# Paired loads, float32r turns and a new order between two attention layers

## What was changed

q, k and v of heads 0 and 1 are loaded as pairs of 64 columns each, so that three loads go away; W is loaded later and turned in step 15. The second prep of head 1 is staged in `parts[0]` instead of `stage`. The turns of the preps take float32r operands, and those in the steady part stand in odd steps. In steps 0 to 3 ScalarE makes all copies to `pt`, later steps have a slightly other split. VectorE makes mask tile 13. For the last head VectorE adds the residual, and GpSimd adds the other 224 columns one head earlier. Two of the four x1 turns stand in step 63. The sum of `w_hl`'s parts by GpSimd is gone, as `v` is now two float32r matmuls with the identity that are added in PSUM. The orders and banks of the seam are new on all engines. The core of the diff:

```diff
-    PREP_STEPS = {1: (0, 1), 2: (11, 12)}
-    PREP_STEPS.update({h: (FIRST_STEP[h] - NB + 2, FIRST_STEP[h] - NB + 4) for h in range(3, HEADS)})
+    PREP_STEPS = {1: (0, 1), 2: (11, 13)}
+    PREP_STEPS.update({h: (FIRST_STEP[h] - NB + 3, FIRST_STEP[h] - NB + 5) for h in range(3, HEADS)})
+    W_STEP = 15
...
+        if k == W_STEP:
+            u.append(("w", k))
...
+    LAST_PE_ORDER = "V0 V1 V2 V3 T0 T1 T2 X0 T3 T4 T5 X1 T6 T7"
+
+
+    LAST_ACT_ORDER = "C0 C1 C2 C3 X0 C4 R0 C5 C6 C7 X1"
...
-    ACT_ORDER = "C0 C1 O0 C2 C3 C4 C5 E0 C6 C7 E1"
+    LAST_PE_ORDER = "V0 V1 V2 V3 T0 T1 T2 X0 T3 T4 T5 X1 T6 T7"
+
+
+    LAST_ACT_ORDER = "C0 C1 C2 C3 X0 C4 R0 C5 C6 C7 X1"
+
+
+    ACT_ORDER = "C0 C1 O0 C2 C3 C4 R0 C5 E0 C6 C7 E1"
...
-    DVE_UNITS = [(6, 7), (5, 6, 7), (6, 7), (6, 7), (5, 7), (5, 6, 7), (5, 6), (1, 6, 7)]
+    DVE_UNITS = [(6, 7), (5, 6, 7), (6, 7), (6,), (5, 7), (6,), (5, 6), (1, 6, 7)]
+
+    SCARCE = 4
 
     def by_dve(s, u):
-        return u in DVE_UNITS[s % len(DVE_UNITS)]
+        return s >= SCARCE and u in DVE_UNITS[s % len(DVE_UNITS)]
...
+        ident_r = sb("ident_r", [P, P], F32R)
...
-            raw = [[sb0(f"raw_{n}{b}", [P, NT, HD]) for n in "qkv"] for b in range(2)]
+            raw_pair = [sb0(f"raw_{n}", [P, NT, 2, HD]) for n in "qkv"]
+            raw = [[t[:, :, b, :] for t in raw_pair] for b in range(2)]
...
-        DVE_MASKS = tuple(range(8)) + (NT - 1,)
-        POOL_MASKS = tuple(range(8, NT - 1))
+        DVE_MASKS = tuple(range(8)) + (NT - 3, NT - 1)
+        POOL_MASKS = tuple(t for t in range(8, NT) if t not in DVE_MASKS)
...
+        def staging(h, i):
+
+            return parts[0][:].rearrange("p a r d -> p (a r d)") if (h, i) == (1, 1) else stage[:]
...
-        SEAM = "x0 fin w0 x1 x2 w1 x3 w2 v0 v1 w3 m0 v2 m1".split()
-        SEAM_END = "v3 m2 m3".split()
+        SEAM = "w00 w01 V w10 fin w11 x2 v0 w20 w21 x3 v1 m0 s0 w30 w31 v2 s1 m1 v3 s2 m2 s3 m3".split()
         FIN_SLOT, FIN_UNIT = unit("fin", STEPS)
         OTHER = 1 - FIN_SLOT
-        X_PAIR = [OTHER, FIN_SLOT, OTHER, FIN_SLOT]
-
-
-        LN_STEPS = [STEPS - NB + 2 * c + 3 for c in range(CHUNKS - 1)]
+        X_PAIR = [OTHER, FIN_SLOT, OTHER, OTHER]
+
+
+        ADD_STEPS = [STEPS - 2 * NB + 2 * (c + 1) for c in range(CHUNKS)]
+        SUM_STEPS = [STEPS - NB + 2 * (c + 1) for c in range(CHUNKS)]
+        ROOT_STEPS = [SUM_STEPS[0] + 2, SUM_STEPS[1] + 2, STEPS - 1]
+        head_bank = [score_ps[:, s, h * 512:(h + 1) * 512] for s in (OTHER, FIN_SLOT) for h in range(2)]
         wh_bank = [turn_ps[0][:], turn_ps[1][:], turn_ps[2][:], o_ps[:].rearrange("p a b -> p (a b)")]
 
+
+        W_BANK = [wh_bank[i] for i in (2, 0, 1, 3, 2, 0, 2, 0)]
+        V_BANK = [head_bank[2], head_bank[3], wh_bank[1], wh_bank[3], wh_bank[1], wh_bank[3], wh_bank[2], wh_bank[0]]
+        M_BANK = [head_bank[3], head_bank[0], head_bank[1], wh_bank[3]]
...
+            def load_pair(n, src, landed):
+
+                sp.dma_start(raw_pair[n][:].rearrange("p t b d -> p t (b d)"), src[:, :, 0:2 * HD]).then_inc(landed, 16)
...
-            load_q(0)
+            load_pair(0, xt_dram, q_in[0])
             load_adj(0)
             load_adj(1)
-            load_qk(1)
-            sp.dma_start(w_raw[:], W.rearrange("(t p) d -> p t d", p=P)).then_inc(w_landed, 16)
             load_adj(2)
             load_adj(3)
-            load_v(0)
-            load_adj(4)
-            load_adj(5)
-            load_v(1)
-            load_adj(6)
-            load_adj(7)
+            load_pair(2, vt_dram, v_in[0])
+            for t in range(4, 8):
+                load_adj(t)
             replicate(1, 0)
+            replicate(1, 1)
             load_adj(8)
             load_adj(9)
-            replicate(1, 1)
             load_qk(2)
+            sp.dma_start(w_raw[:], W.rearrange("(t p) d -> p t d", p=P)).then_inc(w_landed, 16)
...
-            for c in range(NT // CT):
-                pool.wait_ge(unit_emptied, unit("fin", STEPS - NB + 2 * (c + 1))[1] + 1)
-                nc.gpsimd.tensor_tensor(attn[:, c * CT:(c + 1) * CT, :], attn[:, c * CT:(c + 1) * CT, :],
-                                        x_raw[:, c * CT:(c + 1) * CT, :], ALU.add).then_inc(x_added, 1)
-                if c < CHUNKS - 1:
-                    pool.wait_ge(rstd_made, c + 1)
-                    for t in range(c * CT, (c + 1) * CT):
-                        nc.gpsimd.tensor_scalar(attn[:, t, :], attn[:, t, :], mean_var[:, t, 0:1], rstd[:, t:t + 1],
-                                                ALU.subtract, ALU.mult).then_inc(x1_made, 1)
+            HD7 = (HEADS - 1) * HD
+            for c in range(CHUNKS):
+                pool.wait_ge(unit_emptied, unit("fin", ADD_STEPS[c])[1] + 1)
+                rows = attn[:, c * CT:(c + 1) * CT, 0:HD7]
+                nc.gpsimd.tensor_tensor(rows, rows, x_raw[:, c * CT:(c + 1) * CT, 0:HD7], ALU.add).then_inc(x_added, 1)
+            for c in range(CHUNKS - 1):
+                pool.wait_ge(rstd_made, c + 1)
+                for t in range(c * CT, (c + 1) * CT):
+                    nc.gpsimd.tensor_scalar(attn[:, t, :], attn[:, t, :], mean_var[:, t, 0:1], rstd[:, t:t + 1],
+                                            ALU.subtract, ALU.mult).then_inc(x1_made, 1)
...
-                for ot in range(KT):
-                    pool.wait_ge(lo_taken, KT * c + ot + 1)
-                    cols = slice(c * CC, (c + 1) * CC)
-                    nc.gpsimd.tensor_tensor(prob[:, ot, cols], w_hl[:, 0, ot, cols].bitcast(F32),
-                                            w_hl[:, 1, ot, cols].bitcast(F32), ALU.add).then_inc(wh_joined, 1)
...
             def prep(i, slot, n, made):
                 take_unit(n)
                 pe.wait_ge(parts_made, made)
                 for t in range(8):
-                    mm = pe.transpose(score_ps[:, slot, t * P:(t + 1) * P],
-                                      parts[i][:, t, :, :].bitcast(F32).rearrange("p a b -> p (a b)"), ident[:])
+                    mm = pe.transpose(score_ps[:, slot, t * P:(t + 1) * P].bitcast(F32R),
+                                      parts[i][:, t, :, :].rearrange("p a b -> p (a b)"), ident_r[:])
...
+            def turn_w(slot, n):
+
+                take_unit(n)
+                pe.wait_ge(w_landed, 16)
+                for it in range(KT):
+                    for ot in range(KT):
+                        mm = pe.transpose(score_ps[:, slot, it * D + ot * P:it * D + (ot + 1) * P],
+                                          w_raw[:, ot, it * P:(it + 1) * P], ident[:])
...
+            def seam_x(c):
+                if c < CHUNKS - 1:
+                    pe.wait_ge(x1_made, (c + 1) * CT)
+                else:
+                    pe.wait_ge(x1_last_made, CT)
+                if c < 2:
+                    pe.wait_ge(unit_emptied, FIN_UNIT)
+                else:
+                    pe.wait_ge(x1_copied, 1 if c == 2 else 3)
+                for kt in range(KT):
+                    for t in range(CT):
+                        mm = pe.transpose(score_ps[:, X_PAIR[c], kt * CC + t * P:kt * CC + (t + 1) * P],
+                                          attn[:, c * CT + t, kt * P:(kt + 1) * P], ident[:])
+                mm.then_inc(x1_turned, 1)
...
+            def seam_w(c, ot):
+
+                i = KT * c + ot
+                if i < 3:
+                    pe.wait_ge(x1_copied, c + 1)
+                    u = TU - 3 + i
+                    if by_dve(STEPS - 1, u):
+                        pe.wait_ge(dve_copied, dves(STEPS - 1, u))
+                    else:
+                        pe.wait_ge(act_copied, acts(STEPS - 1, u))
+                elif i == 3:
+                    pe.wait_ge(o_taken, STEPS // 2 + 1)
                 else:
-                    pe.wait_ge(x1_last_made, CT)
...
             def seam_v(c):
 
-                pe.wait_ge(wh_joined, KT * (c + 1))
-                if c < 2:
-                    pe.wait_ge(x1_copied, 3 + c)
-                else:
-                    pe.wait_ge(lo_taken, KT * (c + 1))
+                pe.wait_ge(lo_taken, (2, 4, 6, 8)[c])
+                if c == 0:
+                    pe.wait_ge(unit_emptied, FIN_UNIT + 1)
+                elif c == 2:
+                    pe.wait_ge(turned_lo, 4)
+                    pe.wait_ge(norm_made, 2)
                 for h in range(2):
                     for i in range(2):
-                        t = 2 * h + i
+                        cols = slice(c * CC + (2 * h + i) * P, c * CC + (2 * h + i + 1) * P)
                         for ot in range(KT):
-                            mm = pe.transpose(v_bank(c, h)[:, i, ot * P:(ot + 1) * P],
-                                              prob[:, ot, c * CC + t * P:c * CC + (t + 1) * P], ident[:])
+                            for a in range(2):
+                                mm = pe.matmul(v_bank(c, h)[:, i, ot * P:(ot + 1) * P], w_hl[:, a, ot, cols], ident_r[:],
```

(159 more changed lines are left out.)

156 lines of the change are left out of this document (47 added, 109 removed).

## What the kernel has to compute

```python
def L0(x1, x2, v, adj):                       # 8 heads of 32 features
    q, k, vv = heads(x1) * 32 ** -0.5, heads(x2), heads(v)
    scores = einsum('hnd,hmd->hnm', q, k)
    attn = softmax(where(adj > 0, scores, -9e15), axis=-1)
    return einsum('hnm,hmd->hnd', attn, vv)   # heads joined again

def L1(h, adj, W):
    Wh = h @ W.T
    norms = norm(Wh, axis=1, keepdims=True)
    sim = Wh @ Wh.T / (norms * norms.T + 1e-8)
    alpha = softmax(where((adj > 0) | eye(N), sim, -inf), axis=1)
    return alpha @ Wh

x = layernorm(x + L0(x, L0_gnn_x2, L0_gnn_v, adj))
x = layernorm(x + L1(x, adj, L1_gnn_W))
```

## The kernel as it stood

| what | value |
|---|---|
| time, median of 3 (lowest to highest) | 754.91 us (754.89 to 755.13) |
| profiled execution, its own time / its span | 753.16 us / 751.4 us |
| TensorE (PE) busy, share of span | 712.1 us, 95% |
| VectorE (DVE) | 623.6 us, 83% |
| ScalarE (ACT) | 565.8 us, 75% |
| GpSimd (POOL) | 166.0 us, 22% |
| PE busy from 10 to 30 us, granted clock | 14.67 of 20 us, 0.83 |
| PE busy from 30 to 52 us, granted clock | 16.07 of 22 us, 0.92 |
| PE busy from 120 to 524 us, granted clock | 401.12 of 404 us, 1.00 |
| PE busy from 542 to 571 us, granted clock | 23.08 of 29 us, 1.00 |
| PE busy from 571 to 600 us, granted clock | 23.95 of 29 us, 0.88 |

### Profiler output for the unedited kernel

One profiled execution on the slowest core, in us unless ns is written; L12 is line 12 of the kernel. 1 busy time (PEld: TensorE's weight loads), 2 busy tenths in 40 slices (PEclk: granted clock), 3 DMA queues, 4 the chain that ended last, 5 costly groups with the idle time before them and its releaser, 6 DMA issues. The chain is left out here.

```text
span 751.4 us, 16204 instructions
## 1 busy us (share of the span) xinstructions
PE 712.1 (95%) x6120; PEld 568.6 (76%) x6120; DVE 623.6 (83%) x1091; ACT 565.8 (75%) x860; POOL 166.0 (22%) x203
## 2 busy tenths in 40 slices
PE   6879999999999999999999999999876999999995
PEld 5647777777778778778778777777644899999985
DVE  4978898999899898898988989998745768868777
ACT  4759998898899889889988988998749755634121
POOL 3029991101100100110010000013383222222221
PEclk9899999999999999999999999999999899999999
DMA  9993427601340270253034022466300000000001
GB/s 264 306 227 114 144 82 176 120 16 43 84 129 15 58 197 15 58 152 60 2 80 147 15 57 58 110 118 139 85 0 1 1 1 1 1 29 1 29 1 57
DMA packets 97372, 60.03 MB, mean 80 GB/s; under 512 B 85264, under 2 KB 89616, under 8 KB 95248
## 3 DMA queue, kind: packets, MB, share of 16 engines
q1 hardware_dynamic: 95232, 58.73, 30.8%
q10 hardware_dynamic: 2064, 0.26, 0.3%
HBM read 25.43 MB, written 10.49 MB: 48 GB/s over the span
## 5 line engine op out<-in xcount | busy, mean ns | idle before, releaser
L645 PE MATMUL turn_ps<-ident,prob 128*128 128x128 f32 x2048 | 260.8, 273 | 0.1
L884 ACT ACTIVATE prob<-prob,neg_max 128x2048 f32<-128x2048 f32 x128 | 257.7, 2021 | 0.8 <-DVE neg_max L1079 0.8
L645 PEld LDWEIGHTS turn_ps<-ident,prob 128*128 128x128 f32 x2048 | 237.0, 141 | 26.6 <-issue 0.8
L892 ACT COPY pt<-turn_ps 128x512 f32<-128x512 f32 x360 | 194.0, 604 | 64.5 <-PE turn_ps L645 63.2
L625 PE MATMUL score_ps<-k_hl,q_hl 128*128 128x512 f32 x512 | 185.7, 445 | 12.3 <-DVE neg_max L1079 5.9
L1079 DVE CUSTOM_DVE_ANT_0 prob<-score_ps,mask,neg_max 128x1024 f32<-128x1024 f32 x128 | 164.3, 1284 | 32.0 <-PE score_ps L625 18.4
L1079 DVE CUSTOM_DVE_ANT_0 prob<-score_ps,mask 128x1024 f32<-128x1024 f32 x128 | 155.7, 1216 | 2.5 <-PE score_ps L625 2.2
L693 PE MATMUL o_ps<-pt,raw_v 128*32 128x256 f32 x2048 | 125.7, 386 | 0.3 <-DVE pt L1106 0.3
L625 PEld LDWEIGHTS score_ps<-k_hl,q_hl 128*128 128x128 f32 x512 | 77.6, 191 | 46.5 <-DVE neg_max L1079 34.1
L1106 DVE COPY pt<-turn_ps 128x512 f32<-128x512 f32 x152 | 98.6, 684 | 16.0 <-PE turn_ps L645 13.2
L693 PEld LDWEIGHTS o_ps<-pt,raw_v 128*32 128x32 f32 x2048 | 60.4, 110 | 57.4 <-issue 25.3
(11 more groups left out here) (124 smaller groups left out, 569.7 us busy)
## 6 DMA issues: line engine op xcount, KB each, us to landing
adj_in<-in_adj SPq DMA_DIRECT2D x12, 1024.0 KB, 6.4
mask_kept<-mask SPq DMA_DIRECT2D x16, 512.0 KB, 5.1
q_hl<-stage SPq DMA_DIRECT2D x56, 128.0 KB, 2.3
k_hl<-stage SPq DMA_DIRECT2D x56, 128.0 KB, 2.4
attn<-in_adj SPq DMA_DIRECT2D x4, 1024.0 KB, 9.3
raw_q<-in_x SPq DMA_DIRECT2D x8, 256.0 KB, 6.3
raw_v<-in_v SPq DMA_DIRECT2D x8, 256.0 KB, 3.3
x_raw<-in_x SPq DMA_DIRECT2D x1, 2048.0 KB, 9.7
```

The source lines that it names most:

```text
L645: mm = pe.transpose(turn_ps[bank_of(s, u)][:, j * P:(j + 1) * P], prob[:, (s % 2) * QT + i, (g * TG + j) * P:(g * TG + j + 1) * P], ident[:])
L884: nc.scalar.activation(prob[:, slot, :], prob[:, slot, :], ACT.Exp, bias=neg_max[:, r, 1:2], scale=-1.0, accum_out=row_sum[:, r:r + 1]).th ...
L892: nc.scalar.copy(pt[:, g * TG:(g + 1) * TG, i * P:(i + 1) * P], turn_ps[bank_of(s, u)][:].rearrange("p (a b) -> p a b", a=TG)).then_inc(ac ...
```

## On the chip

New time over old: 0.9825, so faster.

The changed kernel takes 740.96 us (median of 4, 740.52 to 741.19) against 754.90 us (median of 4, 753.37 to 755.13). The ratio is 0.9825, with a 95% interval of 0.9808 to 0.9841, so the kernel is 13.9 us faster. One execution of the kernel before, beside the first four experiments, fell in a slower state of the chip (1011.45 us at a granted clock of 0.655) and is left out everywhere. The profiled execution took 740.89 us, with a span of 739.2 us.

The account below looks back on a forecast made before the run. VectorE was taken to pace the first 52 us, TensorE the stretch from 60 to 540 us; between the layers TensorE's work and waits counted. Gains of 7 + 2.5 + 8 = 17.5 us gave 737.5 us, range 729 to 747 us.

Parts of the forecast that it names:

- the start: First 52 us, paced by VectorE: two waits lose their cause, 2.2 + 4.7 = 6.9 us; taken as 7 us.
- the steady part: From 60 to 540 us only TensorE's own work counts; float32r turns in 14 preps save 2.5 us.
- between the layers: From the first x1 turn to layer 1's first product, 46.7 us before: product starts near 580, 8 us less.
- The 4.7 us: At the start, VectorE's wait for head 1's replicas before overwriting the stage goes, as the second prep has its own buffer.
- The 2.2 us behind W: At the start, VectorE's wait for scores behind W's turn goes, as W is turned in step 15.
- The term for the copies: At the start, moving the early copies to ScalarE may give 1 to 3 us more.
- The larger first loads may take some back: At the start, the larger first loads may reduce the gain; no size given.
- one more pass: At the start, mask 13 costs VectorE one more pass; no time given.
- the two ends: Preps' eight turns, 1.09 us: halved by float32r gives 7 us over 14 preps; bound by the weight load, nothing.
- TensorE's own work between the layers: From the first x1 turn to layer 1's first product, about 33 us of TensorE work.
- 5 us for waits: Between the layers, some 5 us of TensorE waits remain beside its work.
- The other side of the forecast: Float32r turns no faster, longer seam, exponentials 0.4 us late in most of 56 steps: near 762 us; chance of slower 0.04.

Follow-up runs that it names:

- the first four experiments: Changed kernel with the old order between the layers (746.81 us), one buffer for head 1's preps (741.63 us), six single loads (740.96 us), or W turned at the start (740.70 us).

## Review

### Why the prediction was right in direction and range, and too large in two of its terms

The forecast was 737.5 us, with 729 to 747 us as its range, and 740.96 us was measured. Its sum was 7 us at the start, 2.5 us in the steady part and 8 us between the layers: 17.5 us. Every second step has one finishing turn on TensorE, and its start is a mark that both traces share. The changed kernel is 3.7 us ahead at the finishing turn of step 16, wins 3.05 us more up to that of step 62, and 5.5 us from there to the first product of layer 1: 12.2 us, which is the difference of the two spans.

**The main cause** of the outcome is idle time of TensorE that went away: 39.3 us of the span before, 26.8 us after, at the same busy time (712.1 and 712.4 us). Most of it went at two places: 3.2 us up to the finishing turn of step 16, where VectorE sets the pace, and 7.0 us between the finishing turn of step 62 and the first product of layer 1; 2.4 us went in the steady part between them. With everything changed but what stands between the layers the kernel took 746.8 us against 754.2 us for the kernel before beside it, 7.4 us less; the new order between the layers takes it on to 741.0 us, 5.9 us less.

**The start: 7 us expected, 7.2 us there by step 2.** The prediction counted 4.7 us for the wait of VectorE for the replicas of head 1, 2.2 us for the wait behind the turn of W, and about 1 to 3 us for copies that move to ScalarE.

- The 4.7 us are real, but the buffer, which the prediction gave as the cause, is one of two that do the same. With one buffer for both preps the kernel took 741.6 us, with single loads instead of pairs 741.0 us, and with both 747.3 us. Each of the two is enough to hide the wait, and only without either does VectorE stand again for 4.27 us. The reason is in the landing times. In the kernel before the replicas of the first prep were issued at 29.4 to 36.3 us and landed with medians of 7.2 and 6.5 us, while the DMA engines were full (share 1.0 from 30 to 43 us). With paired loads they land in 2.4 us, at a share of 0.78 from 30 to 36 us. The pairs move the same bytes in fewer pieces: in the first 60 us 12,824 packets instead of 19,000, at 15.2 and 15.0 MB. With single loads put back in the changed kernel there were 18,999 packets, the replicas of the first prep landed with medians of 6.9 and 6.0 us, and the share from 30 to 36 us was 1.00. This is what the Trainium skill says in "DMA: Bandwidth & Descriptors", section "Why small descriptors are slow (HBM only)": outside transfers from SBUF to SBUF, each packet and each descriptor has a fixed cost beside its bytes, and joining small pieces is worth it only at 256 bytes and below. The trace agrees in kind (the main queue's packets took 92.6% of the engines' time in those 60 us with single loads, 81.7% with pairs); no run here measures the cost of one packet.
- The 2.2 us behind W did not need W's turn to move to step 15; it was enough that its load be issued earlier. With W loaded behind two adj tiles and turned at the start the kernel took 740.7 us, the same as with W in step 15. Its load was issued at 3.5 us and landed near 13.4 us, and TensorE came to the turn at 15.4 us without a wait; in the kernel before it was issued at 11.1 us, behind the loads of head 1, and landed near 16.4 us, when TensorE had stood for 3.5 us. The later first data, told below, are part of the slack. With the turn in step 15, the two steps that hold W's turn take 1.5 us more (17.24 instead of 15.76 us).
- The term for the copies was about right: with VectorE's copies given back to it in steps 0 to 3 the kernel was 2.7 us behind at step 2 and 2.1 us behind at step 62, and took 742.4 us, 1.5 us more. In the changed kernel ScalarE is full there (16.06 of 17 us from 45 to 62 us), and 1.1 us of the lead is lost from step 2 to step 4; with the copies given back only 0.2 us is.
- What was put at nothing is that the first data land later: the first cast starts at 7.89 us instead of 5.90 us, and the first masked scores at 14.36 us instead of 11.70 us. "The larger first loads may take some back" was said without a number. With it the terms add up at step 2: 4.7 + 2.2 + 2.7 - 2.7 = 6.9 us, where 7.2 us are measured; that the sum came out at 7 is partly luck, as this loss and the full gain of the copies cancel. And the pairs are not the cause, or not alone: with single loads the first cast still started at 7.40 us.

**What failed in that step is that the gain of the start was carried to the end undiminished.** Of 7.2 us at step 2 only 3.7 us are left at step 16. The largest losses are 1.1 us by step 4 (ScalarE), 1.2 us from step 8 to 10 (VectorE makes mask tile 13 there and is busy 16.2 of 17.0 us), and 1.8 us from step 14 to 16, of which 1.5 us are W's turn and copy. The prediction took mask tile 13 for "one more pass" and priced W's turn in step 15 at nothing. That the tile is the cause of the 1.2 us is argued from the busy time and not shown: with it given back to GpSimd the same stretch took 18.75 us instead of 17.06 us and the kernel 743.0 us, because VectorE then waited 2.83 us for mask tile 14.

**The steady part: 2.5 us expected, 3.05 us measured, in part by luck.** The forecast was for the turns of the preps. Eight of them take 0.88 instead of 1.09 us; the prediction had put the two ends at half the time and at no change, and had taken a value between. From one finishing turn to the next with a prep between it takes 16.24 instead of 16.58 us: TensorE's busy time falls by 0.22 us (16.46 to 16.24), which is what the eight turns save, and 0.13 us of idle time goes too. But where the next head begins, two steps went up from 15.45 us to between 15.6 and 16.0 us, with TensorE waiting up to 0.40 us for the last replicas of k. The forecast counted only TensorE's own work, and that gives 0.7 of the 3.05 us; the rest is idle time. Up to step 58 the gain is 1.9 us. The other 1.1 us come in steps 58 to 62, where no prep stands: two steps took 16.88 us before, with one wait of 1.46 us for VectorE's row maximum, and take 16.32 us now. The kernel with the old order between the layers shows this as well (16.29 us), so it belongs to the rest of the change, likely to the copies that VectorE no longer makes in these steps; no run tried that alone.

**Between the layers: 8 us expected, 5.5 us measured.** The waits went as foretold, and the step that failed is TensorE's own work, which was to shrink and grew. The residual no longer stands ahead of the last rows, and the last x1 turn starts without a wait at 552.88 us instead of 557.97 us after 2.66 us of waiting.

- TensorE's own work between the layers was put at about 33 us. From the point at which the first x1 turn stood before, 6.72 us earlier now, to the first product it is busy 37.5 us of 41.2 us, where the kernel before was busy 35.7 us of 46.7 us. The turn back is where it grew: a chunk needs 16 matmuls in float32r, 1.98 us in the timeline, in place of 8 turns of 1.04 us.
- The prediction left 5 us for waits, and 3.75 us were measured (10.98 us before). Nearly all of it is one wait that it did not name: scores of layer 1 wait 3.41 us for the third copy of the norms, because that copy stands in VectorE's order behind the last low parts. With the copy ahead of them the wait was 2.21 us and the way from the finishing turn of step 62 to the first product 46.96 us, where kernels with the old place and an unbroken clock take 48.15 us: 1.2 us for the order.
- The clock was put at nothing. In the profiled execution of the changed kernel the granted clock was 0.81 of full speed from 567 to 576 us, part of it at 1.2 GHz, and the six matmuls behind the wait took 2.93 us where others took 1.6; this cost 1.4 us (49.51 against 48.15 us on the same way). In two other kernels with the same wait of 3.41 us the clock stayed at 1.00 and the six took 1.65 us, so it is not the wait alone that decides it. The kernel before lost more in this way: 18 such matmuls took 7.19 us behind its wait of 4.01 us, where 12 of them took 3.00 us at full clock, about 2.7 us too much (an estimate from these two rows).

Two windows of the changed kernel (columns: window, its length in us, busy us of PE, PEld, DVE, ACT and POOL with counts, then granted clock, DMA share, GB/s):

```profile
93.20:110.20 17.00, 15.96 (x150) 11.86 (x148) 16.20 (x26) 14.81 (x23) 12.30 (x12) 1.00 0.24 85
567.00:576.00 9.00, 5.59 (x24) 4.28 (x22) 4.94 (x9) 8.38 (x21) 1.50 (x2) 0.81 0.00 0
```

The first line is the stretch of mask tile 13, where VectorE is busy 16.20 of 17 us; the second is the stretch just ahead of layer 1, where TensorE is busy only 5.59 of 9 us.

The other side of the forecast, a slower kernel through float32r turns that bring nothing and a ScalarE that delays the exponentials in most steps, did not come, though the doubled matmuls of the turn back did lengthen the work between the layers: the float32r turns got faster, and most steps without a prep take 15.35 us for two, as before.

### What to carry to other kernels

A wait that ends on a DMA has two handles, the buffer and the traffic ahead of the transfer; undo them one by one and both look worthless, so undo them together before you say what a change is worth. Work that is moved off the engine that sets the pace is paid where it lands: look at the busy share of the other engine in the same stretch, and at the stretch in which the work now stands. And a lead at one point of the program is not yet a gain: of 7.2 us at step 2 half was gone by step 16, so read the marks further on before you add it up.

### What the runs showed of the hardware

- Float32r turns of 128 columns are only a little faster than float32 ones: 0.88 against 1.09 us for eight in their place, and a mean of 253 against 278 ns for one, on the same 128x128 tiles.
- A wait of TensorE can cost more than its length, and not each time. After the same 3.41 us of idle time, the next six matmuls took 2.92 or 2.93 us in four kernels, 2.56 us in one, and 1.65 us in two; after 2.21 us of idle time, in one kernel, 1.66 us. In the changed kernel the granted clock was 0.53 from 571 to 573 us and 0.62 from 573 to 575 us, and in the two kernels with 1.65 us it was 1.00 throughout; full speed is 2.4 GHz and the lower level 1.2 GHz. So one profiled execution of each kernel does not tell what a change there is worth; compare the way with the clock at 1.00.
- The first load of k landed later in the changed kernel (first cast at 7.89 us against 5.90 us), and it did so with single loads of the old size too (7.40 us; 6.6 us from issue to landing against 5.1 us). In that kernel the loads issued up to then have the order and the sizes of the kernel before. What differs is the tile they land in, where the rows of the two heads lie side by side, so that a load of one head leaves gaps. This points to the tile, but no run changed it alone.
